# A Mamba scan stage: a ring of half buffers for dt, and small VectorE work moved to GpSimd

## The chip, the cores and the metric

The kernel runs on 8 cores of one Trainium2 chip, each with the same program on its own data. The metric is the device time in microseconds of the slowest core. Of a core the text names TensorE (PE in the profile), VectorE (DVE), ScalarE (ACT), GpSimd (POOL) and SyncE (SP); each works through its own instructions in order, and they wait for each other on semaphores.

## The reference

The whole computation is a chain: a Mamba mixer over an image (the change lies here), then a mixture of experts, a sweep of one-dimensional convolutions, and a spectral unit. Every core takes half of the output channels of one of four images; the Mamba part is done in full on each. An image is 4096 tokens of 128 channels. Two branches go through the same Mamba weights, the channels in their order and the channels regrouped, each over 256 inner channels with 16 states:

```
xi, z = x @ W_in.T                      # 256 inner channels each
u     = silu(causal_conv4(xi) + conv_b)
x_dbl = u @ W_x.T                       # the low-rank dt, B and C
dt    = softplus(x_dbl[dt] @ W_dt.T + b_dt)
A     = -exp(A_log)
step:   h = exp(dt_t[..., None] * A) * h + (dt_t * u_t)[..., None] * B_t[:, None, :]
        y_t = einsum('bdn,bn->bd', h, C_t)
out   = ((y + u * D_skip) * silu(z)) @ W_out.T
```

## The kernel before

The function `mamba_stage` treats the 4096 tokens in tiles of 512 and the two branches in turn, so there are 16 units U (4 pairs of tiles, the loop variable i, times q = 0 to 3; the branch is q % 2). While unit U is scanned, the inputs of unit V = U + 1 are prepared, so that V's work stands scattered over the steps n = 0 to 31 of U. The place of everything is written out by hand: each engine has one program with the loop over n in it, and constants such as GATE_AT, TURN_DTU_AT or KEEP_B_AT say at which step an instruction is issued.

A unit has 256 x 16 sequences, 32 groups of 128 partitions. A group n belongs to states 4j to 4j + 3 (j = n // 8) and to a block k = n % 8 of 32 inner channels. Per group:

- ScalarE makes the decay exp(dt * A) (`make_decay`, L672) from `dt_rep`, in which each of the 8 blocks of 32 channels of dt stands four times over the partitions. It is four groups ahead in the program, and the 12 buffers of `decay` let it be further ahead.
- The injected term dtu * B is made as products `prod` of transposed dt * u with B, a quarter of the states at a time, by VectorE (`make_prod`, L757, two per quarter) and ScalarE (L662, eight per quarter). TensorE transposes the product back into PSUM (`make_inject`, L484), two groups ahead, into one of three buffers.
- VectorE does the scan over 512 tokens (`scan`, L779).
- GpSimd multiplies the scanned states by C (`weigh`, L883) in place. `h` has room for 16 groups. TensorE sums over the states (`add_up`, L499) for a batch of four groups, 12 steps behind; the first scan of a batch waits until the batch four before it was summed.
- The last column of each scanned group is the start of the same branch's next tile. VectorE copies it (`keep`, L768) for a batch of four groups at once, one scan after the batch, as a multiplication by a column `one` that lies in PSUM. The weighing of the batch waits for that copy (semaphore `carried`).

The preparation of V during U: TensorE does the order and convolution (`front_order`, `front_conv`), z (`front_z`, steps 5 and 6, L443), x_dbl and dt (`front_x`, `front_dt`); ScalarE the silus at step 4 (L599), between decays 8 and 9. Softplus is done as max(v, 0) + log(1 + exp(-|v|)), with a correction of the rounding in 1 + exp: `act_dt` and `act_exp` make `soft_pos` = max(v, 0) and e = exp(-|v|) in `front` (PSUM) and 1 + e in `dtu`; then

- `correct` (VectorE, L737, step 17): dt = (dtu - 1) - front, the rounding error of 1 + e with its sign turned;
- `act_ln` (ScalarE, L643, step 17): front = log(dtu);
- `subtract` (GpSimd, L866, after its weighing 12): dt = soft_pos - dt;
- `make_dt` (VectorE, L743, step 20): dt = dt + front; this raises `dt_ready`;
- `make_dtu` (GpSimd, L870, ahead of its weighing 16): dtu = dt * u.

TensorE then turns dtu (`turn_dtu`, L473, steps 22 and 23, the first ahead of the injection of scan 25 in its program), ScalarE copies the turned halves (`copy_dtu`, L650, steps 23 and 24), and with the product of step 25 VectorE starts on the next unit's injections.

SyncE has a program of its own (`spread_dt`): wait for `dt_ready`, store dt to memory (L401), wait until it is stored, then load it back into `dt_rep` as two halves of four blocks, four loads each (L408), one per 32 partitions. `dt_rep` has one buffer of 8 blocks, so that the first half waits for decay 27 of the running unit, its last reader, and the second half for decay 31. The decays n = 0 and 4 of the next unit wait for the loads of their half. Two other things wait for these: `out_proj` (TensorE, step 21) for `dt_ready`, since it overwrites `front`, and `turn_b` (step 22) for `carried`, since it overwrites the PSUM bank that holds `one`.

Of the kernel before, what the change touches and what calls it, by code (L numbers as in the profile page):

```python
# [15 lines left out]
ALU = mybir.AluOpType  # L16
# [282 lines left out]
HISTORY_AT = 10  # L299
DECAYS = 12  # L300
FIRST_CONV_AT = {0: (0, (0, 1)), 1: (0, (2, 3)), 2: (1, (0, 1)), 3: (1, (2, 3))}
# [12 lines left out]
def mamba_stage(nc, tag, consts, w, xh, dt_dram, c_dram):  # L314
# [8 lines left out]
    with ExitStack() as ctx:  # L323
# [8 lines left out]
        dt_rep = s.sb("dt_rep", [C, BLOCKS_OF_32, NT])  # L332
# [54 lines left out]
        one = held[:, TB * B_ROWS:TB * B_ROWS + 1]  # L387
# [9 lines left out]
        @block.sync  # L397
        def _(sp):
            def spread_dt(U, first=False):
                sp.wait_ge(dt_ready, U + 1)  # L400
                sp.dma_start(dt_dram.rearrange("(h c) t -> c h t", h=2), dt[:]).then_inc(dt_stored, 16)  # L401
                sp.wait_ge(dt_stored, 16 * U + 16)
                for g in range(2):
                    blocks = slice(HALF_BLOCKS * g, HALF_BLOCKS * (g + 1))
                    if not first:
                        sp.wait_ge(decayed, GROUPS * U - BLOCKS_OF_32 + HALF_BLOCKS * (g + 1))
                    for part in range(PARTS):
                        sp.dma_start(dt_rep[32 * part:32 * (part + 1), blocks],  # L408
                                     dt_dram.rearrange("(k c) t -> c k t", c=32)[:, blocks]).then_inc(
                            dt_loaded[g][part], 16)  # L410

            spread_dt(0, first=True)
            for i in range(PAIRS):
                for q in range(4):
                    if 4 * i + q + 1 < UNITS:
                        spread_dt(4 * i + q + 1)
            for g in range(2):
                for part in range(PARTS):
                    sp.wait_ge(dt_loaded[g][part], 16 * UNITS)

        @block.tensor
        def _(pe):
# [34 lines left out]
            def turn_b(V):  # L457
                pe.wait_ge(front_step, STEPS * V + 6)
                if V:
                    pe.wait_ge(prod_dve, DVE_PRODS * QUADS * V)  # L460
                    pe.wait_ge(carried, BATCHES * (V + 1) + KEEP_B_AT // PARTS)
                for t in range(TB):
                    mm = nc.tensor.transpose(b_held[:, t], x_dbl[0:B_ROWS, C * t:C * (t + 1)],
                                             consts["ident"][0:B_ROWS, 0:B_ROWS])
                mm.then_inc(b_turned, 1)
# [38 lines left out]
            def out_proj(U, V):  # L504
                pe.wait_ge(gated, U + 1)
                if V < UNITS:
                    pe.wait_ge(corrected, V + 1)
                    pe.wait_ge(dt_ready, V + 1)
                nc.tensor.matmul(front[:, 0], w["out"][:, 0], y[:, 0], start=True, stop=False)
                nc.tensor.matmul(front[:, 0], w["out"][:, 1], y[:, 1], start=False,  # L510
                                 stop=True).then_inc(out_ready, 1)
# [71 lines left out]
        def _(act):  # L583
# [57 lines left out]
            def act_ln(V):  # L641
                act.wait_ge(corrected, V + 1)
                nc.scalar.activation(front[:], dtu[:], ACT.Ln).then_inc(front_step, 1)  # L643
# [21 lines left out]
            def make_decay(U, n):  # L665
# [6 lines left out]
                nc.scalar.activation(decay[:, (GROUPS * U + n) % DECAYS], dt_rep[:, k], ACT.Exp,  # L672
# [59 lines left out]
        def _(dve):  # L732
# [7 lines left out]
            def make_dt(V):  # L740
                dve.wait_ge(less, V + 1)
                dve.wait_ge(front_step, STEPS * V + 13)
                nc.vector.tensor_tensor(dt[:], dt[:], front[:], ALU.add).then_inc(dt_ready, 1)  # L743

# [18 lines left out]

            def keep(U, b, v):

                dve.wait_ge(scanned, GROUPS * U + PARTS * (b + 1) + 8)
                at = state_at(U, PARTS * b)
                nc.vector.tensor_tensor(carry[:, v, PARTS * b:PARTS * (b + 1)], h[:, at:at + PARTS, NT - 1],  # L768
                                        one.to_broadcast([C, PARTS]), ALU.mult).then_inc(carried, 1)
# [52 lines left out]
            nc.vector.memset(one, 1.0)  # L822
# [4 lines left out]
            make_dt(0)  # L827
# [3 lines left out]
            for i in range(PAIRS):  # L831
                for q in range(4):
                    U, V = 4 * i + q, 4 * i + (q + 1)
                    vq, wq = (q + 1) % 4, (q + 2) % 4
                    for n in range(GROUPS):
                        scan(U, n, q % 2)
                        if n % PARTS == 0:
                            if n:
                                keep(U, n // PARTS - 1, q % 2)
                            elif U:  # L840
                                keep(U - 1, BATCHES - 1, (q - 1) % 2)
# [9 lines left out]
                        if n == 20 and V < UNITS:  # L851
                            make_dt(V)
# [5 lines left out]
            keep(U - 1, BATCHES - 1, 1)  # L858
# [4 lines left out]
        def _(pool):  # L863
# [3 lines left out]

            def make_dtu(V, q):
# [3 lines left out]
            def history(V, q):  # L872
                pool.wait_ge(front_step, STEPS * (V - 1) + 1)
                nc.gpsimd.tensor_copy(x_in[:, q % 2, q // 2, 0:HIST],
                                      x_in[:, q % 2, 1 - q // 2, NT:NT + HIST]).then_inc(hist_ready, 1)

# [14 lines left out]
            subtract(0)  # L891
            make_dtu(0, 0)
            for i in range(PAIRS):
                for q in range(4):
                    U, V = 4 * i + q, 4 * i + (q + 1)
                    for n in range(GROUPS):
                        if n == 16 and V < UNITS:
                            make_dtu(V, (q + 1) % 4)
                        weigh(U, n)
                        if n == HISTORY_AT and V + 1 < UNITS:  # L900
                            history(V + 1, (q + 2) % 4)
                        if n == 12 and V < UNITS:
                            subtract(V)
                        if n == 24 and q % 2 == 0:
# [1396 lines left out]
```

## Time and profile before

| | us |
|---|---|
| median of three runs | 2150.48 (2149.56 to 2150.95) |
| the profiled execution | 2154.04 |
| its span, on its slowest core (core 4) | 2152.0 |
| the span of the other cores | 2130.4 to 2149.1 |
| the scan stage on core 4, first scan to last | 75 to 928 |
| VectorE busy in the span | 1469.2 (68%) |
| GpSimd busy in the span | 800.5 (37%) |

The profile is of one execution. Busy time counts the instructions of an engine from start to end; neighbours overlap a little, so that the distance from start to start is what a queue pays. A wait is the idle time of an engine ahead of an instruction, put down to the semaphore that came last. The shares of the whole span mix this stage with the later ones, where VectorE and GpSimd have little to do; what follows is therefore cut to the stage, and mostly to the unit that starts at 452.4 us.

### The profile page before, as it was taken

The numbers are of one execution on the slowest core, as the hardware profiler recorded it, in microseconds if no ns is written. First come the engines' busy times: TensorE is split into PE (matmuls) and PEld (weight loads), VectorE is DVE, ScalarE is ACT, GpSimd is POOL, SyncE is SP. The second block draws the span as 40 slices with busy tenths as digits, with TensorE's granted clock in tenths as the row PEclk, the third lists the DMA queues.
The fourth block names the chain that finished last, engine by engine and source line by source line (L and its number), as shares of the span: only waits on it lengthen the run. The fifth ranks groups of instructions, "written<-read, shape, count | busy, mean of one in ns | idle before, by whom it ended". The sixth has DMA issues, their size and how long they took to land. (4 is left out here: it accounts for less than half of the span.)

```text
span 2152.0 us, 63105 instructions; the slowest of 8 cores (2130.4 to 2152.0 us)
## 1 busy us (share of the span) xinstructions
PE 1833.7 (85%) x27614; PEld 1191.2 (55%) x27614; DVE 1469.2 (68%) x2850; ACT 1039.3 (48%) x1615; POOL 800.5 (37%) x651
## 2 busy tenths in 40 slices
PE   6688888888888888778987899989999889999984
PEld 2344444444444444334456788878888556656652
DVE  3599999999999999956855544455555435544551
ACT  4689989999899988812121000051000234333440
POOL 0388888888888888830023100000022000000000
PEclk9799999999999999888988899999999989999996
DMA  2322222222222222230031020020000341222133
GB/s 71 88 68 72 70 70 70 70 69 70 70 70 70 70 70 70 49 112 1 0 104 42 3 67 4 4 47 4 4 4 4 74 144 42 59 81 57 47 67 96
DMA packets 88822, 121.03 MB, mean 56 GB/s; under 512 B 26305, under 2 KB 53185, under 8 KB 87362
## 3 DMA queue, kind: packets, MB, share of 16 engines
q1 hardware_dynamic: 68146, 87.37, 15.6%
q10 hardware_dynamic: 20400, 29.63, 4.9%
q8 instruction: 216, 3.54, 0.7%
q14 instruction: 60, 0.49, 0.1%
HBM read 96.00 MB, written 20.97 MB: 54 GB/s over the span
## 5 line engine op out<-in xcount | busy, mean ns | idle before, releaser
L883 POOL TENSOR_TENSOR mamba_h<-mamba_h,mamba_c_rep 128x512 f32<-128x512 f32 x512 | 636.4, 1278 | 129.2 <-DVE mamba_carry L768 128.5
L779 DVE TENSOR_TENSOR_SCAN mamba_h<-mamba_decay,mamba_carry,mamba_inject 128x512 f32<-128x512 f32 x512 | 628.4, 1266 | 38.5 <-ACT mamba_decay L672 31.7
L1369 PE MATMUL sweep_bank<-sweep_state,sweep_taps 128*128 128x64 bf16 x13500 | 456.9, 194 | 56.8 <-DVE sweep_state L1467 25.7
L1369 PEld LDWEIGHTS sweep_bank<-sweep_state,sweep_taps 128*128 128x128 bf16 x13500 | 425.8, 98 | 90.2 <-DVE sweep_state L1467 68.3
L484 PEld LDWEIGHTS mamba_inject<-sb_ident,mamba_prod 128*128 128x128 f32 x2048 | 248.4, 148 | 350.5 <-DVE mamba_h L779 225.7
L484 PE MATMUL mamba_inject<-sb_ident,mamba_prod 128*128 128x128 f32 x2048 | 328.8, 291 | 100.1 <-DVE mamba_h L779 88.0
L672 ACT ACTIVATE mamba_decay<-mamba_dt_rep,sb_a_log 128x512 f32<-128x512 f32 x512 | 350.7, 710 | 52.9 <-DMA mamba_dt_rep<-dt_kept 39.1
L1880 PE MATMUL spectral_product_bank<-spectral_x,sb_matrices 128*32 128x256 f32 x4096 | 264.0, 382 | 0.8 <-DVE spectral_x L2032 0.8
L662 ACT ACTIVATE mamba_prod<-mamba_dtu_t,mamba_b_t 128x256 f32<-128x256 f32 x512 | 234.7, 495 | 4.6 <-PE mamba_inject L484 4.1
L1467 DVE SCALAR_TENSOR_TENSOR sweep_state<-sweep_bank,wide 128x64 bf16<-128x64 f32 x250 | 60.1, 241 | 241.4 <-PE sweep_bank L1369 241.3
L499 PE MATMUL mamba_y_bank<-mamba_h,sb_sum_sel 128*32 128x512 f32 x1024 | 151.9, 669 | 6.1 <-POOL mamba_h L883 6.1
L757 DVE TENSOR_TENSOR mamba_prod<-mamba_dtu_t,mamba_held 128x1024 f32<-128x1024 f32 x128 | 153.0, 1196 | 5.0 <-ACT mamba_dtu_t L650 5.0
L1880 PEld LDWEIGHTS spectral_product_bank<-spectral_x,sb_matrices 128*32 128x32 f32 x4096 | 116.9, 111 | 62.4 <-issue 11.5
L1539 POOL TENSOR_TENSOR sweep_taps_rest<-sb_sweep,sweep_taps 128x1152 f32<-128x1152 f32 x4 | 9.5, 2378 | 377.1 <-ACT sweep_taps L1496 377.1
L435 PE MATMUL mamba_front<-mamba_x_in,sb_conv_w 128*128 128x512 f32 x256 | 134.4, 615 | 1.1 <-DVE sb_a_log L818 1.1
L1971 DVE COPY products<-spectral_product_bank 128x512 f32<-128x512 f32 x64 | 68.8, 1076 | 82.8 <-PE spectral_product_bank L1880 82.7
L1971 DVE COPY first_products<-spectral_product_bank 128x512 f32<-128x512 f32 x64 | 69.1, 1079 | 82.0 <-PE spectral_product_bank L1880 81.8
L2010 ACT ACTIVATE first_products<-spectral_product_bank 128x512 f32<-128x512 f32 x64 | 70.9, 1107 | 106.5 <-PE spectral_product_bank L1880 106.5
L2010 ACT ACTIVATE products<-spectral_product_bank 128x512 f32<-128x512 f32 x64 | 70.3, 1102 | 100.8 <-PE spectral_product_bank L1880 100.8
L204 ACT ACTIVATE norm_t_unused<-norm_t_bias 128x1 f32<-128x1 f32 x2 | 0.4, 203 | 245.1 <-DVE norm_t_bias L245 245.1
L1574 POOL TENSOR_TENSOR x_sb<-x_sb,wide 128x64 f32<-128x64 f32 x64 | 30.8, 482 | 236.5 <-DVEq L1460 134.1
L1490 ACT ACTIVATE sweep_phi<-sweep_phi_bank 128x512 f32<-128x512 f32 x2 | 1.2, 598 | 213.5 <-PE sweep_phi_bank L1345 213.5
(257 smaller groups left out, 2258.8 us busy)
## 6 DMA issues: line engine op xcount, KB each, us to landing
mamba_dt_rep<-dt_kept SPq DMA_DIRECT2D x128, 256.0 KB, 4.4
mamba_c_rep<-c_kept ACTq DMA_DIRECT2D x64, 256.0 KB, 3.6
dt_kept<-mamba_dt SPq DMA_DIRECT2D x16, 512.0 KB, 2.8
sweep_table<-in_forward SPq DMA_DIRECT2D x2, 3072.0 KB, 13.2
fwd<-in_forward ACTq DMA_DIRECT2D x16, 384.0 KB, 4.5
spectral_inv<-in_backward SPq DMA_DIRECT2D x16, 384.0 KB, 4.1
sweep_raw<-in_m_all SPq DMA_DIRECT2D x4, 1024.0 KB, 11.4
uhat<-products SPq DMA_DIRECT2D x3, 1024.0 KB, 7.1
```

The source lines that it names most:

```text
L435: mm = nc.tensor.matmul(front[:, half], conv_in[:, j, half * C:(half + 1) * C], x_in[:, q % 2, q // 2, j:j + NT], start=(j == 0), stop=(j ...
L484: mm = nc.tensor.transpose(inject[:, (GROUPS * U + n) % 3, C * t:C * (t + 1)], prod[:, j % 2, t, k].rearrange("p n c -> p (n c)"), consts[ ...
L499: mm = nc.tensor.matmul(y_bank[32 * k:32 * (k + 1), half], w["sum_sel"][:], h[:, state_at(U, PARTS * b + k)], start=False, stop=(j == QUAD ...
L662: nc.scalar.activation(prod[:, j % 2, t, :, part], dtu_by_32[:, t], ACT.Identity, scale=b_t[:, q % 2, t, n:n + 1]).then_inc(prod_act, 1)
L672: nc.scalar.activation(decay[:, (GROUPS * U + n) % DECAYS], dt_rep[:, k], ACT.Exp, scale=neg_a[:, n:n + 1]).then_inc(decayed, 1)
L757: nc.vector.tensor_tensor(prod[:, j % 2, t].rearrange("p k n c -> p n k c"), dtu_t[:, t].unsqueeze(1).to_broadcast(lanes).rearrange("p n ( ...
L779: nc.vector.tensor_tensor_scan(h[:, state_at(U, n)], decay[:, (GROUPS * U + n) % DECAYS], inject[:, (GROUPS * U + n) % 3], carry[:, v, n:n ...
L883: nc.gpsimd.tensor_tensor(h[:, at], h[:, at], c_rep[:, U % 2, j], ALU.mult).then_inc(weighed, 1)
L1369: mm = nc.tensor.matmul(out, taps[:, k % 2, q, j], state[:, slot, part, j:j + SIDE], start=False, stop=(part == 2 and j == KERNEL - 1))
L1880: mm = nc.tensor.matmul(product_bank[QS * tile:QS * (tile + 1), n % BANKS, e], matrices[:, EACH * m + e], x[:, g % 2, tile], start=True, s ...
L1971: copy(product[g % 2][:, :, EACH * m:EACH * (m + 1)].rearrange("q f e -> q e f"), product_bank[:, n % BANKS]).then_inc(kept, 1)
L2010: keep(act, lambda out, src: nc.scalar.activation(out, src, ACT.Copy), g, m, kept_act)
```

## The change

Three parts of `mamba_stage` are changed; what is computed is the same.

1. `dt_rep` becomes a ring of three half buffers of four blocks (it was two halves in one tile). The half g of unit U is the half number G = 2U + g and goes to buffer G % 3; its load waits for the last decay that read half G - 3. A first half thus waits for a unit that is long done, a second half for decay 27 of the running unit.
2. The last addition of softplus goes from VectorE to GpSimd. ScalarE writes the logarithm over its input in `dtu` (SBUF) instead of into `front` (PSUM), and GpSimd reads it there. GpSimd subtracts after its weighing 13 (it was 12), adds after weighing 14, and multiplies by u ahead of weighing 16, as before.
3. The copy of the last column (`keep`) goes from VectorE to GpSimd, right ahead of the weighing of its batch, as a plain copy; it no longer waits for one more scan. The column `one` goes away, and with it the wait of `turn_b`; `out_proj` no longer waits for `dt_ready`.

```diff
+MAKE_DTU_AT = 16
+DT_GROUPS = 3
-        dt_rep = s.sb("dt_rep", [C, BLOCKS_OF_32, NT])
+        dt_rep = s.sb("dt_rep", [C, DT_GROUPS, HALF_BLOCKS, NT])
...
                 for g in range(2):
                     blocks = slice(HALF_BLOCKS * g, HALF_BLOCKS * (g + 1))
-                    if not first:
-                        sp.wait_ge(decayed, GROUPS * U - BLOCKS_OF_32 + HALF_BLOCKS * (g + 1))
+                    G = 2 * U + g
+                    if G >= DT_GROUPS:
+                        last_unit, last_half = divmod(G - DT_GROUPS, 2)
+                        sp.wait_ge(decayed, GROUPS * (last_unit + 1) - BLOCKS_OF_32 + HALF_BLOCKS * (last_half + 1))
                     for part in range(PARTS):
-                        sp.dma_start(dt_rep[32 * part:32 * (part + 1), blocks],
+                        sp.dma_start(dt_rep[32 * part:32 * (part + 1), G % DT_GROUPS],
...
-                    pe.wait_ge(carried, BATCHES * (V + 1) + KEEP_B_AT // PARTS)
...
-                    pe.wait_ge(dt_ready, V + 1)
...
-                nc.scalar.activation(front[:], dtu[:], ACT.Ln).then_inc(front_step, 1)
+                nc.scalar.activation(dtu[:], dtu[:], ACT.Ln).then_inc(front_step, 1)
...
-                nc.scalar.activation(decay[:, (GROUPS * U + n) % DECAYS], dt_rep[:, k], ACT.Exp,
+                nc.scalar.activation(decay[:, (GROUPS * U + n) % DECAYS],
+                                     dt_rep[:, (2 * U + k // HALF_BLOCKS) % DT_GROUPS, k % HALF_BLOCKS], ACT.Exp,
...
-            def make_dt(V):
-                dve.wait_ge(less, V + 1)
-                dve.wait_ge(front_step, STEPS * V + 13)
-                nc.vector.tensor_tensor(dt[:], dt[:], front[:], ALU.add).then_inc(dt_ready, 1)
...
-            def keep(U, b, v):
-
-                dve.wait_ge(scanned, GROUPS * U + PARTS * (b + 1) + 8)
-                at = state_at(U, PARTS * b)
-                nc.vector.tensor_tensor(carry[:, v, PARTS * b:PARTS * (b + 1)], h[:, at:at + PARTS, NT - 1],
-                                        one.to_broadcast([C, PARTS]), ALU.mult).then_inc(carried, 1)
...
+            def make_dt(V):
+                pool.wait_ge(less, V + 1)
+                pool.wait_ge(front_step, STEPS * V + 13)
+                nc.gpsimd.tensor_tensor(dt[:], dt[:], dtu[:], ALU.add).then_inc(dt_ready, 1)
...
+            def keep(U, b, v):
+                pool.wait_ge(scanned, GROUPS * U + PARTS * (b + 1) + 8)
+                at = state_at(U, PARTS * b)
+                nc.gpsimd.tensor_copy(carry[:, v, PARTS * b:PARTS * (b + 1)],
+                                      h[:, at:at + PARTS, NT - 1]).then_inc(carried, 1)
...
                     for n in range(GROUPS):
-                        if n == 16 and V < UNITS:
+                        if n == MAKE_DTU_AT and V < UNITS:
                             make_dtu(V, (q + 1) % 4)
+                        if n % PARTS == 0:
+                            keep(U, n // PARTS, q % 2)
                         weigh(U, n)
...
-                        if n == 12 and V < UNITS:
+                        if n == 13 and V < UNITS:
                             subtract(V)
+                        if n == 14 and V < UNITS:
+                            make_dt(V)
```

## Rows read from the trace of the kernel before

**Rows 1.** Busy time by unit: engines, PE's granted clock, DMA share, GB/s.

```profile
131.60:185.10 53.50, 46.03 (x244) 23.91 (x244) 51.51 (x55) 48.33 (x83) 45.67 (x37) 0.94 0.28 70
...
398.30:452.50 54.20, 47.08 (x244) 24.85 (x244) 51.67 (x56) 48.34 (x83) 44.51 (x36) 0.91 0.28 69
452.50:504.80 52.30, 44.72 (x244) 22.89 (x243) 51.35 (x55) 48.33 (x83) 45.60 (x37) 0.97 0.28 70
...
826.70:880.50 53.80, 42.68 (x234) 21.69 (x232) 51.50 (x55) 47.53 (x82) 44.26 (x35) 0.94 0.28 70
```

**Rows 2.** Waits of VectorE, 131 to 928 us: us in total, times, longest.

```profile
DVE mamba_h L779 <- ACT mamba_decay L672: 19.5, 14, 1.9
DVE mamba_h L779 <- PE mamba_inject L484: 4.3, 7, 0.6
DVE mamba_skip L798 <- PE mamba_front L510: 2.7, 3, 1.6
DVE wide L798 <- PE mamba_front L510: 1.8, 3, 0.9
```

**Rows 3.** Waits of GpSimd, 131 to 928 us.

```profile
POOL mamba_h L883 <- DVE mamba_carry L768: 96.6, 48, 5.0
POOL mamba_dt L866 <- DVE mamba_dt L737: 28.2, 14, 2.2
```

**Rows 4.** Waits of ScalarE, 131 to 928 us.

```profile
ACT mamba_decay L672 <- DMA mamba_dt_rep<-dt_kept: 38.5, 22, 3.4
```

**Rows 5.** Timeline of VectorE: start us, us, engine, line, operation.

```profile
459.45 1.27 DVE L779 TENSOR_TENSOR_SCAN mamba_h<-mamba_decay,mamba_carry,mamba_inject 128x512 f32<-128x512 f32 x1
460.64 0.13 DVE L768 TENSOR_TENSOR mamba_carry<-mamba_h,mamba_held 128x4 f32<-128x4 f32 x1
460.69 4.79 DVE L779 TENSOR_TENSOR_SCAN mamba_h<-mamba_decay,mamba_carry,mamba_inject 128x512 f32<-128x512 f32 x4
...
466.48 1.28 DVE L779 TENSOR_TENSOR_SCAN mamba_h<-mamba_decay,mamba_carry,mamba_inject 128x512 f32<-128x512 f32 x1 [0.95 <-ACT mamba_decay L672]
...
481.75 1.22 DVE L737 SCALAR_TENSOR_TENSOR mamba_dt<-mamba_dtu,mamba_front 128x1024 f32<-128x1024 f32 x1
...
487.60 1.22 DVE L743 TENSOR_TENSOR mamba_dt<-mamba_dt,mamba_front 128x1024 f32<-128x1024 f32 x1
...
495.46 1.20 DVE L757 TENSOR_TENSOR mamba_prod<-mamba_dtu_t,mamba_held 128x1024 f32<-128x1024 f32 x1
```

**Rows 6.** Timeline of GpSimd, the same unit.

```profile
478.53 0.19 POOL L874 COPY mamba_x_in<-mamba_x_in 128x3 f32<-128x3 f32 x1
...
483.05 2.35 POOL L866 TENSOR_TENSOR mamba_dt<-mamba_soft_pos,mamba_dt 128x1024 f32<-128x1024 f32 x1 [1.86 <-DVE mamba_dt L737]
485.35 3.75 POOL L883 TENSOR_TENSOR mamba_h<-mamba_h,mamba_c_rep 128x512 f32<-128x512 f32 x3
489.05 2.37 POOL L870 TENSOR_TENSOR mamba_dtu<-mamba_dt,mamba_u 128x1024 f32<-128x1024 f32 x1
491.37 20.00 POOL L883 TENSOR_TENSOR mamba_h<-mamba_h,mamba_c_rep 128x512 f32<-128x512 f32 x16
```

**Rows 7.** Timeline of GpSimd in a later stage: an instruction behind its own.

```profile
1180.87 3.76 POOL L1560 TENSOR_TENSOR sweep_mix<-sweep_mix,sb_sigma 128x1024 f32<-128x1024 f32 x2
1184.70 4.66 POOL L1563 TENSOR_TENSOR sb_matrices<-sweep_mix 128x1024 f32<-128x1024 f32 x2
```

**Rows 8.** Timeline of ScalarE, the same unit as rows 5.

```profile
485.04 1.03 ACT L643 ACTIVATE mamba_front<-mamba_dtu 128x1024 f32<-128x1024 f32 x1
...
494.16 0.58 ACT L650 ACTIVATE mamba_dtu_t<-mamba_front 128x512 f32<-128x512 f32 x1
```

**Rows 9.** Timeline of TensorE, the same unit.

```profile
462.75 1.03 PE L443 MATMUL mamba_front<-mamba_x_in,sb_in 128*128 128x512 f32 x2
...
492.34 0.66 PE L473 MATMUL mamba_front<-sb_ident,mamba_dtu 128*128 128x128 f32 x4
```

**Rows 10.** All scans by line: duration ns min/median/max.

```profile
L779 DVE TENSOR_TENSOR_SCAN mamba_h<-mamba_decay,mamba_carry,mamba_inject x512: 1248/1272/1282, 75.2 to 927.1; 128x512 f32<-128x512 f32 x171
```

More of the change, by code:

```diff
@@ L386, in mamba_stage @@
         b_held = held[:, 0:TB * B_ROWS].rearrange("p (t r) -> p t r", t=TB)
-        one = held[:, TB * B_ROWS:TB * B_ROWS + 1]
         def state_at(U, n):
@@ L398, in _, with spread_dt @@
         def _(sp):
-            def spread_dt(U, first=False):
+            def spread_dt(U):
                 sp.wait_ge(dt_ready, U + 1)
@@ L404, in spread_dt @@
                     blocks = slice(HALF_BLOCKS * g, HALF_BLOCKS * (g + 1))
-                    if not first:
-                        sp.wait_ge(decayed, GROUPS * U - BLOCKS_OF_32 + HALF_BLOCKS * (g + 1))
+                    G = 2 * U + g
+                    if G >= DT_GROUPS:
+                        last_unit, last_half = divmod(G - DT_GROUPS, 2)
+                        sp.wait_ge(decayed, GROUPS * (last_unit + 1) - BLOCKS_OF_32 + HALF_BLOCKS * (last_half + 1))
                     for part in range(PARTS):
-                        sp.dma_start(dt_rep[32 * part:32 * (part + 1), blocks],
+                        sp.dma_start(dt_rep[32 * part:32 * (part + 1), G % DT_GROUPS],
                                      dt_dram.rearrange("(k c) t -> c k t", c=32)[:, blocks]).then_inc(
                             dt_loaded[g][part], 16)
-            spread_dt(0, first=True)
+            spread_dt(0)
             for i in range(PAIRS):
@@ L821, in _ @@
                 nc.vector.memset(z, 0.0)
-            nc.vector.memset(one, 1.0)
             nc.vector.memset(xh[:, 0:PAD], 0.0)
@@ L826, in _ @@
             correct(0, first=True)
-            make_dt(0)
             keep_b(0, 0)
@@ L836, in _ @@
                         scan(U, n, q % 2)
[L837 to L841, printed above, removed]
                         for a in DVE_STEPS[n % 8]:
@@ L850, in _ @@
                             correct(V)
-                        if n == 20 and V < UNITS:
-                            make_dt(V)
                         if n == 22:
@@ L857, in _ @@
             U = UNITS
-            keep(U - 1, BATCHES - 1, 1)
             end_gate(U, 0)
@@ L891, in _ @@
             subtract(0)
+            make_dt(0)
             make_dtu(0, 0)
```

## The prediction

> **What bounds the kernel now.** I read the busy shares in slices first: between about 75 and 928 us, the scan stage, VectorE is the only engine that is nearly never idle. So I cut the stage into its 16 units (one unit is 32 scans) and read the busy table by unit [rows 1]. The units 1 to 14 run from 131.6 to 880.5 us, 53.5 us each. In a quick one VectorE is busy 51.35 us of 52.3. The table of waits of VectorE over these 14 units [rows 2] adds up to 28.3 us, 2.0 per unit, so VectorE's own work sets a pace of 53.5 - 2.0 = 51.5 us. Most of the waiting, 19.5 us, is for the decay: once per unit, at scan 9. GpSimd waits 96.6 + 28.2 us [rows 3], 8.9 per unit: it has room. ScalarE waits 38.5 us for the spread dt [rows 4], 2.75 per unit, ahead of decays that VectorE needs only later.
>
> Below, c is the end of the `correct` instruction in the unit whose rows I follow: 481.75 + 1.22 = 482.97 [rows 5].
>
> **What leaves VectorE.** The last addition of softplus takes 1.22 us [rows 5]. Instructions overlap by about 0.1: four scans in a row take 4.79 us, of which the last is 1.27, so (4.79 - 1.27) / 3 = 1.17 from start to start. The addition is thus worth 1.13. The eight copies of the carry are nearly hidden in the pipeline: with one between them two scans start 460.69 - 459.45 = 1.24 us apart [rows 5], so a copy costs 0.07, and eight cost 0.5. Together 1.66 us: VectorE's own work falls to 49.8 us per unit.
>
> **What comes to GpSimd.** The addition has the shape of the subtraction: 2.35 us, and 2.30 until the next starts (483.05 to 485.35) [rows 6]. The trace has no carry copy on GpSimd. Nearest is its copy of three columns, 0.19 us [rows 6]; far above lies a weighing of 128x512, 1.25 us ((20.00 - 1.28) / 15) [rows 6]; below, a copy costs nothing where GpSimd would have waited for the scan anyhow. Four elements per row are nearest to three, so I take 0.19. Behind it the weighing now waits for GpSimd's own copy. An own wait shows where 1180.87 + 3.76 = 1184.63 is followed at 1184.70 [rows 7]: 0.07. So 0.26 per copy, 2.1 per unit. GpSimd's load is then 32 x 1.25 + 3 x 2.3 + 0.2 (history) + 0.6 (a store of a weighing's size in every second unit) + 2.1 = 49.8 us: no slack to waste, but under any pace that I arrive at.
>
> **The chain of dt.** This is what is late next. Today: subtraction c+0.08 to c+2.43, three weighings, multiplication by u from c+6.08 to c+8.45 (489.05 + 2.37) [rows 6]. After the change: subtraction until c+2.38 (start to start), one weighing 3.63, addition 5.93, one weighing 7.18, multiplication ending c+9.53. The subtraction is asked for one weighing later, which uses 1.25 of the 2.0 us (28.2 / 14) that GpSimd waits ahead of it [rows 3]; the logarithm ends at 485.04 + 1.03, c+3.1 [rows 8], before c+3.63, and that it goes to SBUF instead of PSUM costs nothing that this cover does not hide (without it, some 0.1 us). So dtu is 1.1 us later. Behind it stand the transposes of TensorE (first one at 492.34 [rows 9]) and ScalarE's two copies, the second ending at 494.16 + 0.58 [rows 8], 2.4 us after the first transpose began. TensorE, held at the first transpose, also holds the injection of scan 25. Now c + 9.53 + 0.1 + 2.4 = c+12.0, and VectorE's product can begin at about c+12.1. VectorE itself is sooner: it began that product at c+12.49 (495.46) [rows 5], and with 1.13 and two copies less it arrives at c+11.2. A new wait of 0.9 us per unit; between 0, if the product's inputs come 1 us quicker, and 2.2, if TensorE stands at its lower clock there and its transposes and injection take twice their 0.66.
>
> **The ring of half buffers.** It lets the four loads of a first half start when dt is stored, and those of the second half after decay 27 instead of 31. Loads, bytes and queue are unchanged. ScalarE's 2.75 us of waiting should go. How much of it reaches VectorE? The wait at scan 9 is the end of another chain: scan 4 (ends 460.72) frees the injection, then come the two z projections of TensorE, the last ending at 463.78 [rows 9], then a silu, a table load and the decay, and scan 9 starts at 466.48, after a wait of 0.95 [rows 5]. In that unit ScalarE was not late. An earlier ScalarE brings the mean of 1.4 (19.5 / 14) down to this 0.95, and not to nothing. Two carry copies less in that window let VectorE arrive 0.13 sooner, so 1.1 stays; gain 0.3. Bounds: 0 and 0.45. The other waits are (4.3 + 2.7 + 1.8) / 14 = 0.6 [rows 2]. They go with TensorE's clock: the unit at 398.3 has a granted clock of 0.91 and takes 54.2 us, that at 452.5 has 0.97 and takes 52.3 [rows 1]. I keep half of them, 0.3; the skip's share lies inside the wait for the product. TensorE's waits for carry and for dt that the diff drops gain nothing by themselves.
>
> The trace shows scans between 1248 and 1282 ns whatever GpSimd does beside them [rows 10], and weighings at an even 1.25 us from start to start under running scans [rows 6]: neither holds the other up. The Trainium skill (SBUF — State Buffer, section Who interferes with whom) says that VectorE and GpSimd share one port pair as an exclusive lock, and that a VectorE instruction with two SBUF inputs contends with a GpSimd instruction that reads SBUF. By that rule the added work would cost nothing while VectorE's second inputs stand in PSUM, and its full length if they did not; the even durations say the first. The second is rival 4.
>
> **Sum.** A unit: 49.8 + 1.1 + 0.9 + 0.3 = 52.1 us, 1.4 less than 53.5. Fifteen units (0 to 14) give 21.0. The last has no next unit; it gains the eight copies, 0.5. At the start, before the first scan, the addition is on the path with nothing beside it: 2.35 + 0.07 instead of 1.22, 1.2 lost. Together 20.3 us. The profiled execution took 2154.0 us (span 2152.0), 3.6 above the median of 2150.5; less 20.3 it would be 2133.7, and from the median **2130 us**, 0.95% faster.
>
> **Rivals.**
> 1. The dt chain is fully covered and the clock-bound waits vanish too: 49.8 + 1.1 = 50.9 per unit, 2.6 x 15 + 0.5 - 1.2 = 38 us gained, 2112 us. For it: GpSimd reaches the subtraction with time left. Against: the chain's lengths are fixed sums, 1.1 later against a VectorE that is 1.3 sooner.
> 2. The wait for dt takes the place of what left. If the product waits 2.2 instead of 0.9, the unit is 53.4 and the gain 0.1 x 15 - 0.7 = 1 us: 2150. For it: TensorE waits longer at the transposes, and where it idles the rows show lower clocks. Against: it has out_proj and an injection right ahead of them.
> 3. GpSimd becomes the bound, the slower side. Without copies it has 47.7 us per unit; at k per copy 47.7 + 8k. It decides from k = 0.55 (52.1), eats the whole gain at 0.73, and at the weighing's 1.25 it gives 57.7: 4.2 x 15 = 63 us slower, and 0.7 for the start less the last unit, 2214; at 0.85, 2166. For it: no row has a copy with such a stride on GpSimd, and a weighing waits behind every copy. Against: 0.19 for three columns.
> 4. The two engines lock each other out: 2.35 + 8 x 0.19 = 3.9 us per unit would come back on VectorE, 52.1 + 3.9 = 56.0, 2.5 x 15 = 38 us slower, 2189. Against: rows 10. This is the page's rule above in its costly case.
> 5. The ring does not move the loads, because storing dt ends no sooner than decay 27. Then the waits stay as they are, 0.3 for scan 9 and 0.3 of the rest: 0.6 x 15 = 9 us less gain, 2139.
>
> **How the numbers follow.** Forecast 0.55 (its own range 2118 to 2142), rival 1 0.15, rival 2 0.15, rival 3 0.07, rival 4 0.02, rival 5 0.06. A measurement here tells 0.2%, 4.3 us, from no change. Faster by more, under 2146.2: the forecast, rivals 1 and 5 (0.76) and 0.05 of rival 2 that ends short of 2.2: 0.81. Within: 0.09 of rival 2 and 0.01 of rival 3. Slower: the rest, 0.01 of rival 2 and 0.08 of rivals 3 and 4, together 0.09. The range from 2112 to 2148 leaves out some 0.05 below, the lower half of rival 1, and some 0.15 above, the upper half of rival 2 and rivals 3 and 4.
>
> **What would show it.** VectorE's lines without the addition and the carry copies, at unchanged scan lengths; a unit of about 52 us; in VectorE's waits one for scan 9 near 1.1, and a new one of about 0.9 at the product of step 25 or at scan 25; ScalarE's wait for the spread dt gone; GpSimd's copies at about 0.2 us with 0.07 behind; the multiplication by u ending near c+9.5. A unit of under 51 or over 53, GpSimd without idle time, or copies above half a microsecond would make me wrong.

## The result and the profile after

The changed kernel takes **2126.16 us** (median of 4 runs, 2123.40 to 2128.80), the kernel before 2150.02 us in the runs beside it (2146.23 to 2150.95). The ratio is 0.9892, 95% interval 0.9880 to 0.9905: faster by 1.1%, where 0.95% (2130 us) was predicted. The profiled execution took 2128.8 us with a span of 2127.0 us on core 0, 25.2 us less than the 2154.0 us of the profiled execution before. In some executions, of any of these kernels, the cores of one die show a lower granted clock and a longer time; ratios leave these out, and single units are read on a core of the other die.

The busy table by unit, changed kernel, core 0 (columns as in [rows 1]): a quick unit, a longer one, and, as the last row, a stretch inside the longer unit that is looked at below (TensorE's 6.8 us ahead of the `skip` instruction):

```profile
181.19:232.81 51.62, 44.50 (x244) 23.00 (x243) 49.92 (x47) 48.09 (x84) 48.01 (x45) 0.97 0.23 73
...
284.43:337.58 53.15, 45.91 (x244) 23.88 (x243) 49.87 (x46) 48.31 (x83) 49.04 (x45) 0.94 0.30 71
...
473.40:480.20 6.80, 6.71 (x20) 2.99 (x21) 4.68 (x5) 6.77 (x12) 6.80 (x5) 0.54 0.21 77
```

Unit by unit, the starts of scan 0 give a mean of 51.97 us for the units 1 to 14 (from 129.45 to 857.05), against 53.50 before; on the other seven cores it is 51.78 to 52.13, before 53.17 to 53.63. Over all eight cores the mean unit goes from 53.40 to 51.92 us, 1.48 less. Most units take 51.6 to 51.7 us, some 52.6 to 53.2. Fourteen units at 1.53 us are 21.4 of the 25.2 us; unit 0 (56.41 to 53.54) and the last one (47.78 to 46.45) give 4.2, and the first scan starts 0.7 later. VectorE's own work in a quick unit has gone from 51.35 [rows 1] to 49.9 us.

The waits, changed kernel, 131 to 910 us: of VectorE, which answer to [rows 2] (us in total, times, longest):

```profile
DVE mamba_h L769 <- ACT mamba_decay L673: 13.3, 14, 1.5
DVE wide L788 <- PE mamba_front L511: 8.3, 7, 2.3
DVE mamba_skip L788 <- PE mamba_front L511: 6.8, 7, 1.8
DVE mamba_b_t L744 <- PE mamba_held L465: 0.3, 1, 0.3
```

of GpSimd, which answer to [rows 3 and 7]:

```profile
POOL mamba_dt L846 <- DVE mamba_dt L739: 25.0, 14, 1.8
POOL mamba_carry L865 <- DVE mamba_h L769: 12.0, 17, 2.0
POOL mamba_h L874 <- POOL mamba_carry L865: 2.6, 15, 0.2
```

and of ScalarE and of SP's queue, the first of which answers to [rows 4]:

```profile
ACT mamba_decay L673 <- DMA mamba_dt_rep<-dt_kept: 10.5, 12, 1.6
```

```profile
SPq L411 <- DMA dt_kept<-mamba_dt: 36.8, 14, 2.9
...
SPq L411 <- ACT mamba_decay L673: 1.3, 3, 0.5
```

The same queue in the kernel before, 131 to 928 us:

```profile
SPq L408 <- ACT mamba_decay L672: 59.6, 14, 5.6
SPq L406 <- ACT mamba_decay L672: 54.1, 14, 4.0
```

Three things are to be seen. VectorE still waits 28.7 us, 2.05 per unit, as much as before; but 15.1 us of it, where [rows 2] have 4.5, stand at the `skip` instruction after scan 22 (its output is `wide` in one half of the units, `skip` in the other), where out_proj (L511) ends last. GpSimd's idle time is down from 8.9 to 2.8 us per unit. And SP's loads of the spread dt wait for the store of dt, and for decays 1.3 us in all instead of 113.7.

The lines of the moved work, changed kernel, grouped by line and form (busy us, mean ns, then the idle time ahead):

```profile
L769 DVE TENSOR_TENSOR_SCAN mamba_h<-mamba_decay,mamba_carry,mamba_inject 128x512 f32<-128x512 f32 x512 | 619.6, 1263 | 24.4 <-ACT mamba_decay L673 23.8 <-PE mamba_inject L486 0.7
...
L851 POOL TENSOR_TENSOR mamba_dt<-mamba_dt,mamba_dtu 128x1024 f32<-128x1024 f32 x16 | 37.8, 2363 | 0.1
...
L865 POOL COPY mamba_carry<-mamba_h 128x4 f32<-128x4 f32 x128 | 24.6, 192 | 37.2 <-DVE mamba_h L769 37.1
```

The addition takes 2.36 us on GpSimd, the carry copy 0.19, and the scans are no longer than in [rows 10].

The unit around `correct` on each engine, changed kernel; its end is c = 469.86 + 1.21 = 471.07. VectorE, which answers to [rows 5]:

```profile
454.72 1.28 DVE L769 TENSOR_TENSOR_SCAN mamba_h<-mamba_decay,mamba_carry,mamba_inject 128x512 f32<-128x512 f32 x1 [0.89 <-ACT mamba_decay L673]
...
469.86 1.21 DVE L739 SCALAR_TENSOR_TENSOR mamba_dt<-mamba_dtu,mamba_front 128x1024 f32<-128x1024 f32 x1
...
480.42 0.75 DVE L788 SCALAR_TENSOR_TENSOR wide<-mamba_x_in,sb_columns,mamba_front 128x512 f32<-128x512 f32 x1 [2.34 <-PE mamba_front L511]
...
484.75 1.20 DVE L754 TENSOR_TENSOR mamba_prod<-mamba_dtu_t,mamba_held 128x1024 f32<-128x1024 f32 x1
```

GpSimd, which answers to [rows 6]:

```profile
471.15 2.35 POOL L846 TENSOR_TENSOR mamba_dt<-mamba_soft_pos,mamba_dt 128x1024 f32<-128x1024 f32 x1 [1.71 <-DVE mamba_dt L739]
...
474.70 2.37 POOL L851 TENSOR_TENSOR mamba_dt<-mamba_dt,mamba_dtu 128x1024 f32<-128x1024 f32 x1
...
478.24 2.37 POOL L855 TENSOR_TENSOR mamba_dtu<-mamba_dt,mamba_u 128x1024 f32<-128x1024 f32 x1
```

TensorE, which answers to [rows 9]:

```profile
472.32 0.66 PE L486 MATMUL mamba_inject<-sb_ident,mamba_prod 128*128 128x128 f32 x4 [2.78 <-DVE mamba_h L769]
...
474.53 1.94 PE L501 MATMUL mamba_y_bank<-mamba_h,sb_sum_sel 128*32 128x512 f32 x8
476.40 1.12 PE L486 MATMUL mamba_inject<-sb_ident,mamba_prod 128*128 128x128 f32 x4
477.31 1.92 PE L510 MATMUL mamba_front<-mamba_y,sb_out_proj 128*128 128x512 f32 x2
479.02 1.36 PE L511 MATMUL mamba_front<-mamba_y,sb_out_proj 128*128 128x512 f32 x2
...
481.11 0.66 PE L475 MATMUL mamba_front<-sb_ident,mamba_dtu 128*128 128x128 f32 x4
```

and ScalarE, which answers to [rows 8]: two of the four products that end the last quarter, and the second copy of dtu.

```profile
478.71 0.89 ACT L663 ACTIVATE mamba_prod<-mamba_dtu_t,mamba_b_t 128x256 f32<-128x256 f32 x2
...
482.91 0.59 ACT L651 ACTIVATE mamba_dtu_t<-mamba_front 128x512 f32<-128x512 f32 x1
```

The multiplication by u ends at 480.61, c+9.54 (predicted c+9.53), the copies of dtu at 483.50, c+12.4 in this unit and c+11.98 in a quick one (predicted c+12.0), and the product starts at c+12.2 in a quick unit (predicted c+12.1), c+13.7 in this one. What made this unit late is in TensorE's rows: it stood 2.78 us, after which four transposes take 1.12 us instead of 0.66 and out_proj 1.92 + 1.36. The granted clock over 473.4 to 480.2 is 0.54, near the lower of the two levels (1.2 GHz of 2.4); VectorE waits 2.34 us for out_proj's end.

The gap by itself does not tell a late unit from a quick one. The quick unit at 181.19 has the same gap, and the same slow sums behind it, but its out_proj is quick again:

```profile
212.57 0.66 PE L486 MATMUL mamba_inject<-sb_ident,mamba_prod 128*128 128x128 f32 x4 [2.78 <-DVE mamba_h L769]
...
214.79 1.94 PE L501 MATMUL mamba_y_bank<-mamba_h,sb_sum_sel 128*32 128x512 f32 x8
...
217.23 1.02 PE L510 MATMUL mamba_front<-mamba_y,sb_out_proj 128*128 128x512 f32 x2
```

Its granted clock is 0.57 from 214.8 to 217.2 and 1.00 from there to 219.2. On core 0 the 2.78 us stand in each of the units 0 to 14; the lower clock behind them lasts longer in some, and why it does no run shows.

### The profile page after: what moved, and what is told of

It reads as the page before. It is cut to its first block and busy times, and to the rows that moved or that the text cites. A ratio compares the mean times of both kernels' runs of the same rounds, so it can differ in the third digit from the quotient of the medians.

```text
span 2127.0 us, 63103 instructions; the slowest of 8 cores (2104.2 to 2127.0 us)
## 1 busy us (share of the span) xinstructions
PE 1816.4 (85%) x27614; PEld 1181.8 (56%) x27614; DVE 1444.0 (68%) x2705; ACT 1039.8 (49%) x1615; POOL 858.7 (40%) x795
## 5 line engine op out<-in xcount | busy, mean ns | idle before, releaser
L769 DVE TENSOR_TENSOR_SCAN mamba_h<-mamba_decay,mamba_carry,mamba_inject 128x512 f32<-128x512 f32 x512 | 619.6, 1263 | 24.4 <-ACT mamba_decay L673 23.8
L486 PEld LDWEIGHTS mamba_inject<-sb_ident,mamba_prod 128*128 128x128 f32 x2048 | 242.5, 145 | 343.8 <-DVE mamba_h L769 228.2
```

The lines of the kernel that those rows point to most:

```text
L486: mm = nc.tensor.transpose(inject[:, (GROUPS * U + n) % 3, C * t:C * (t + 1)], prod[:, j % 2, t, k].rearrange("p n c -> p (n c)"), consts[ ...
L769: nc.vector.tensor_tensor_scan(h[:, state_at(U, n)], decay[:, (GROUPS * U + n) % DECAYS], inject[:, (GROUPS * U + n) % 3], carry[:, v, n:n ...
```

## The experiments

Each ratio is against the kernel before, run beside it on the same chip. Times of different chips are not comparable: the kernel before had medians of 2167.42, 2151.79 and 2159.29 us on the three that were used. "Mean unit" is that of the units 1 to 14, on core 0 unless all eight cores are named; "steady unit" is the period that most units share.

**The ring alone.** Before, with only this part of the change, and with it the new index in the loads, their waits and the decays:

```
-        dt_rep = s.sb("dt_rep", [C, BLOCKS_OF_32, NT])
+        dt_rep = s.sb("dt_rep", [C, DT_GROUPS, HALF_BLOCKS, NT])
...
```

> The kernel before with the ring of three half buffers alone; the addition and the carry copies stay on VectorE. My theory: ScalarE's wait for the spread dt (38.5 us over units 1 to 14) goes nearly to nothing, but VectorE gets only what was late because of it, the scan-9 wait from 1.4 down to about 0.95 per unit and some of the injection waits, 0.3 to 0.7 per unit: 5 to 10 us, ratio to before 0.995 to 0.998. Rival 'the ring is the change': all of VectorE's waiting goes (2.0 per unit, 30 us, ratio 0.986). Rival 'ScalarE's wait was free': ratio 0.999 to 1.001, scan-9 wait unchanged.

Measured: ratio 0.9945 (0.9932 to 0.9958); mean unit 52.34, steady 52.20. Waits of VectorE and of ScalarE, ring alone, 131 to 900 us:

```profile
DVE mamba_h L783 <- ACT mamba_decay L675: 10.8, 14, 0.8
```

```profile
ACT mamba_gate L602 <- PE mamba_front L446: 37.0, 28, 2.4
ACT mamba_decay L675 <- DMA mamba_dt_rep<-dt_kept: 9.2, 15, 1.4
```

On the other cores the mean is 52.33 to 52.50, where before had 53.17 to 53.63; over all eight it is 52.39 for 53.40. The ring alone takes off 1.0 us per unit, where the theory gave it 0.3 to 0.7. The wait at scan 9 falls from 19.5 [rows 2] to 10.8 us, and the waits for the injection have gone too. What is left of the wait at scan 9 ends with ScalarE waiting for the z projection (37.0 us of the gate).

**The change without the ring.** The same lines undone in the changed kernel.

> The changed kernel with the ring taken back to the two halves in one buffer. Theory: the scan-9 wait goes back up by 0.3 to 0.5 per unit, 5 to 10 us slower than the changed kernel, 2131 to 2136 us, ratio to before 0.991 to 0.9935. Rival 'the ring is the change': nearly all of the gain is lost, ratio 0.998 or more. Rival 'the faster VectorE reaches decay 4 of the next unit while it still waits for its load': more than 10 us slower, and a wait of VectorE for a decay at scan 4 to 8.

Measured: 2167.34 and 2168.68 us, with 2164.07 to 2171.89 for the kernel before; mean unit 53.54, over all eight cores 53.58. Nothing is left of the gain: the theory missed, and the rival that the ring is the change told the time. Waits of VectorE, of ScalarE and of SP's queue, changed kernel without the ring:

```profile
DVE mamba_h L766 <- ACT mamba_decay L671: 26.7, 14, 2.2
...
DVE mamba_h L766 <- PE mamba_inject L484: 6.1, 11, 0.7
```

```profile
ACT mamba_decay L671 <- DMA mamba_dt_rep<-dt_kept: 33.8, 18, 3.1
```

```profile
SPq L409 <- ACT mamba_decay L671: 58.2, 14, 5.0
SPq L407 <- ACT mamba_decay L671: 54.0, 14, 4.0
```

VectorE's waits sum to 49.0 us over the window (the two rows, 15.6 at `skip` and 0.6 at the copy of B), 3.5 per unit against 2.0 before: what its own work lost, it waits longer. So its own work alone did not set the pace of the kernel before. Of the 20.7 us that it waits more, 11.1 stand at `skip`, where the changed kernel waits too, and 7.2 at scan 9. The link that the ring cuts is in SP's rows: the loads of the spread dt wait 112 us for decays, 8 us per unit, ScalarE then waits for the loads, and scan 9 for a late decay. That the ring is needed for the gain is shown; that the loop behind it (decay, load of dt, decay, silu, scan) by itself holds the unit at 53.5 us is argued from these rows.

**The carry copies alone.** Before, with the copies of the carry on GpSimd, no ring.

> The kernel before with only the carry copies moved to GpSimd. Theory: 0.07 each off VectorE, of which the two ahead of scan 9 are eaten by its wait: 6 x 0.07 = 0.4 per unit, 6 us, ratio 0.997; GpSimd's copies at 0.19 us with 0.07 behind, and GpSimd still waits several us per unit. Rival 'the copies load GpSimd': dtu later, a new wait at the product of step 25, ratio 1.000 or more. Rival 'copies on VectorE cost their full 0.13': 1.06 per unit, 16 us, ratio 0.9925.

Measured: ratio 1.0014 (0.9981 to 1.0047), mean unit over all eight cores 53.40, as before. Waits of VectorE:

```profile
DVE mamba_h L770 <- ACT mamba_decay L670: 24.9, 14, 2.1
```

No gain, where the theory gave a small one: what the copies free, 0.4 us per unit, is waited for at scan 9 (19.5 before, 24.9 here). The rival's new wait at the product of step 25 is not there.

**Ring and carry copies, addition still on VectorE.**

> The kernel before with the ring and the carry copies on GpSimd, but the last addition of softplus still on VectorE; against the changed kernel only the move of the addition is undone. The three chains that end within 0.3 us of each other in the changed kernel (out_proj for the skip; ScalarE's products to c+8.5 and behind them injection 24, the turn of B, its copy at c+9.65; dtu's copies at c+12.0) hold the product of step 25 at c+12.2, where the ring alone has it at c+12.5 by VectorE's own work. Theory: of the addition's 1.13 us only about 0.15 per unit came out; this run has the product at c+12.35, a unit of 51.7 to 51.9, and is within 4 us of the changed kernel, ratio to before 0.988 to 0.992. Rival 'the addition's move gave its 1.13': 16 us slower than the changed kernel, ratio 0.996 to 0.998.

Measured: ratio 0.9847 (0.9793 to 0.9901); steady unit 51.78, the product of step 25 at c+12.37. Waits of VectorE:

```profile
...
DVE wide L793 <- PE mamba_front L511: 2.7, 4, 0.8
```

The steady unit of the whole change is 51.62, so moving the addition is worth 0.16 us per unit of the 1.13 that it takes off VectorE. The rest is waited for at `skip`: 2.7 us here, 15.1 with the addition moved, 0.89 per unit. Unit and product came as expected. The ratio is below the expected 0.988, but in time this run and the whole change can't be told apart: their intervals overlap, and the kernel before lay between 2151.76 and 2171.94 us on this chip. The mean units over all eight cores give the shares of the change: before 53.40, with the ring 52.39, with the copies as well 51.98, with the addition as well 51.92.

**`skip` one scan later.** In the changed kernel:

```
-                        if n == 22:
+                        if n == 23:
                             end_skip(i, U, q)
```

> The changed kernel with VectorE's skip addition one scan later (after scan 23 instead of 22). In the changed kernel VectorE waits 16 us there in 15 units for TensorE's out_proj. Theory of two chains side by side: the dt chain ends at c+12.1, so VectorE now meets it at scan 25 or at the product of step 25 and waits 0.7 to 0.9 there; gain 0.1 to 0.4 per unit, 2 to 6 us, 2120 to 2124 us. Rival 'out_proj alone was late, the dt chain is covered': the 1.08 per unit is gained, 15 us, 2110 us, and no new wait. Rival 'the skip is asked for by TensorE's second transposes': same time or slower.

Measured: ratio 0.9883 (0.9854 to 0.9911), units of 51.6 to 51.8, over all eight cores a mean of 51.73. Waits of VectorE:

```profile
DVE mamba_h L769 <- ACT mamba_decay L673: 12.6, 14, 1.0
DVE mamba_b_t L744 <- PE mamba_held L465: 8.8, 12, 0.8
```

The units of 52.6 to 53.2 go on this core, 0.3 us in the mean (0.2 over all eight), a gain of the size that the theory had; in time it can't be told from the changed kernel. The place was missed: the wait moves from `skip` not to scan 25 or the product but to the copy of B (L744), which still runs at c+9.65. In a quick unit, then, out_proj was not alone in holding VectorE.

**`skip` later and the multiplication by u one weighing sooner.** As above, with `MAKE_DTU_AT = 15`.

> The changed kernel with the skip one scan later and the multiplication by u right behind the addition. Theory: ScalarE's products still hold the copy of B at c+9.65 and scan 24 behind it, so the unit stays 51.6 to 51.7 as with the late skip alone, ratio 0.986 to 0.989; dtu's copies end at c+11.6 or a bit later and wait for nobody. Rival 'the dt chain sets the pace': 0.6 to 0.9 per unit less, 50.8 to 51.0, ratio 0.980 to 0.984.

Measured: ratio 0.9891 (0.9838 to 0.9944), steady unit 51.62 as without it, the product still at c+12.19, although the multiplication ends 1.1 us sooner. So dtu is not what the product waits for. The chain that ends at the same time runs elsewhere: ScalarE's last products of the quarter (c+8.5), the injection of scan 24 that TensorE holds for them, behind it the transposes of B (c+9.6), and the copy of B (c+9.65). Two of its rows, ScalarE and VectorE, in a unit with c = 159.08:

```profile
166.71 0.90 ACT L663 ACTIVATE mamba_prod<-mamba_dtu_t,mamba_b_t 128x256 f32<-128x256 f32 x2
```

```profile
168.73 0.22 DVE L744 COPY mamba_b_t<-mamba_held 128x64 f32<-128x64 f32 x1 [0.84 <-PE mamba_held L465]
```

That these products hold the copy is read from the order of the rows; no run made them sooner.

**out_proj three steps sooner.** In the changed kernel `if n == 21: out_proj` became `n == 18`, to put it into TensorE's idle gap.

> The changed kernel with TensorE's out_proj at step 18 instead of 21, where TensorE otherwise idles 2.8 us for scan 18. In the changed kernel VectorE waits about 1.05 per unit for out_proj at the skip; one scan later it waited for the same queue at the copy of B (0.65 to 0.8). Theory of two chains side by side: that wait goes, and the dt chain, which ends at c+12.1, now shows as a wait of 0.6 to 0.9 at scan 25 or at the product of step 25; unit 51.4 to 51.7, ratio to before 0.986 to 0.989. Rival 'only TensorE's queue was late': no new wait, unit 50.7, ratio 0.980 to 0.984.

Measured: 2158.83 us, ratio 1.0033 (1.0001 to 1.0065), by the ratios 1.4% behind the changed kernel; units from 51.6 to 54.6. Theory and rival both missed. Timeline of TensorE, this kernel:

```profile
473.27 1.10 PE L510 MATMUL mamba_front<-mamba_y,sb_out_proj 128*128 128x512 f32 x2 [1.68 <-DVE mamba_dt L739]
474.21 1.02 PE L511 MATMUL mamba_front<-mamba_y,sb_out_proj 128*128 128x512 f32 x2
...
481.75 1.09 PE L486 MATMUL mamba_inject<-sb_ident,mamba_prod 128*128 128x128 f32 x4 [3.24 <-ACT mamba_prod L663]
...
483.32 1.11 PE L475 MATMUL mamba_front<-sb_ident,mamba_dtu 128*128 128x128 f32 x4
```

out_proj itself now takes 1.10 + 1.02 us instead of 1.92 + 1.36, and `skip` waits no more. But the gap has moved: TensorE stands 3.24 us for ScalarE's product, and after it the transposes of B and dtu take 1.1 instead of 0.66, so the copies of dtu end at c+13.65. VectorE waits 16.1 us for the copy of B and 11.1 us for injections. The lower clock falls on one place or the other: on this core out_proj takes 1.95 us and the first transposes of dtu 1.11 in 11 of 15 units, and in the other four out_proj takes 2.8 to 3.6 us and these transposes 0.66.

Two more followed in the same direction. With the multiplication sooner as well (`MAKE_DTU_AT = 15`):

> As the run before, and the multiplication by u right behind the addition (ahead of weighing 15 instead of 16), so dtu ends at c+8.4 instead of c+9.5. Theory: both chains are shorter than VectorE's 11.2 now, so about 0.9 per unit comes back against the changed kernel, unit 50.7 to 51.0, ratio 0.980 to 0.985. Rival 'GpSimd's load is the pace by then' (49.8 without any wait): unit 51.3 or more, GpSimd without idle time. Rival 'the dt chain was covered': no difference to the run before.

Measured: ratio 1.0073 (1.0026 to 1.0120), units mixed between 51.6 and 54.6; dtu ended at c+8.42 as expected, the time did not follow (0.980 to 0.985 was expected). And with the z projection one step sooner too (`Z_AT = (4, 5)`, before (5, 6)):

> As the run before, and the z projections at steps 4 and 5 instead of 5 and 6. Theory: the wait at scan 9 is the chain from scan 4 over the z projections; anchored at scan 3 it is 1.2 us shorter and the wait of 1.0 per unit goes; VectorE's own work is 49.85 and GpSimd's 49.8, so the unit is 50.0 to 50.5 and the ratio 0.973 to 0.980. Rival 'ScalarE's own queue of silus and table loads sets scan 9': the wait stays, unit as in the run before. Rival 'GpSimd becomes the bound': unit 50.5 or more with VectorE waiting at the first scan of a batch or at the subtraction's product.

Measured: ratio 0.9965 (0.9930 to 0.9999), all units 52.9, where 50.0 to 50.5 was expected. The wait at scan 9 is down to 8.9 us over 15 units, from 15.1: shorter, but not gone as expected.

**More copies on GpSimd.** In the changed kernel, beside each carry copy:

```
+  for k in range(4):
+      nc.gpsimd.tensor_copy(spare[:, k], h[:, at:at + PARTS, NT - 1])
```

> The changed kernel with four more copies of the same four columns ahead of each carry copy, into a spare tile that nobody reads: GpSimd's load goes from 49.8 to 49.8 + 8 x 4 x 0.15 = 54.6 per unit. Theory: GpSimd is then the bound, unit 54.4 to 54.9, ratio to before 1.005 to 1.011, GpSimd's wait ahead of the subtraction gone. Rival 'GpSimd has more room than I reckon': unit 53 or less. Rival 'a small copy costs its full 0.19 and more in a row': unit 56 or more, ratio above 1.018.

Measured: ratio 0.9994 (0.9963 to 1.0026), mean unit 53.4 where 54.6 was expected. Waits of GpSimd, with the four copies:

```profile
POOL mamba_h L877 <- POOL mamba_carry L868: 2.6, 15, 0.2
POOL mamba_dt L847 <- DVE mamba_dt L740: 1.6, 2, 0.8
```

But for 1.6 us GpSimd waits for nothing but itself: it has become the bound, as rival 3 told it, only it needs 32 more copies per unit. The copies are cheaper than their 0.19 us: one starts 0.124 us after the other (the first of four at 466.56, the carry copy behind them at 467.06). 32 x 0.124 = 4.0 us on the 49.2 that it had (51.97 less 2.8 idle) make 53.2, and with the 0.3 that it still waits 53.5, near the 53.4 measured.

**`skip` later and the z projection one step sooner.** In the changed kernel `n == 23` for `skip` and `Z_AT = (4, 5)`.

> The changed kernel with the skip one scan later and the z projections at steps 4 and 5. Theory: the wait at scan 9 falls from 1.0 to 0.5 or 0.6, not to zero, since ScalarE's two table loads and four silus become the longer way; everything from scan 18 to the product of step 25 as with the late skip alone; unit 51.1 to 51.3, ratio 0.983 to 0.987. Rival 'the earlier projections only move TensorE's idle time and with it the lower clock': unit above 51.6.

Measured: **ratio 0.9755 (0.9701 to 0.9810)**, 2107.26 to 2129.09 us, better than expected. The changed kernel was not run beside it, so the two are compared by their units. The busy table by unit and the waits of VectorE, this kernel, core 0:

```profile
177.40:228.26 50.86, 44.59 (x244) 23.25 (x243) 49.90 (x47) 47.78 (x83) 47.99 (x45) 0.97 0.31 74
```

```profile
DVE mamba_b_t L744 <- PE mamba_held L465: 8.8, 12, 0.8
```

Every unit on this core takes 50.9 us, with VectorE's work unchanged at 49.9; over all eight cores the mean is 50.93, 1.0 less than the changed kernel's 51.92. Of this the later `skip` gave 0.2 and the sooner z projections 0.8 (51.73 to 50.93). The decay's row is gone from VectorE's waits: the wait at scan 9 sums to 2.6 us over 15 units, from 15.1, and is 0.13 from unit 1 on, where 0.5 to 0.6 was expected. It was TensorE's z projections, not the decay itself, that held that scan.

**Five places at once.** As above, with `MAKE_DTU_AT = 15`, `TURN_B_AT = 23` and `KEEP_B_AT = 24`.

> All three chains shortened: skip after scan 23, multiplication by u ahead of weighing 15, the turn of B at step 23 behind the first turn of dtu, its copy after scan 24, and the z projections at steps 4 and 5. Theory: scan 24 waits for injection 24 only, the product of step 25 begins at c+11.4 to 11.7 instead of 12.2, the wait at scan 9 is 0.5; unit 50.4 to 50.8, ratio to before 0.977 to 0.983. Rival 'GpSimd's load of 49.8 holds the pace': VectorE waits at scans for sums that GpSimd is late with, unit 51 or more. Rival 'TensorE falls to its lower clock in the new gap before the first turn': unit 51.6 or more and an injection wait at scan 25.

Measured: ratio 0.9789 (0.9728 to 0.9851). Steady unit 50.66, inside what was expected, but the mean on core 0 is 51.04, over all eight cores 50.89: the copy of B no longer waits, and the injection does instead, which is no gain in time over two places. The product starts at c+11.96, later than the 11.4 to 11.7 expected. Waits of VectorE:

```profile
DVE mamba_h L769 <- PE mamba_inject L486: 7.4, 12, 1.0
```

## Why the prediction was right, and where a step of it failed

**The sum.** A unit was forecast at 52.1 and took 51.97; with the ends the sum was 20.3 us. The medians differ by 23.9, the profiled executions by 25.2. The size of the gain was right, its parts were not all.

**What leaves VectorE** held: 49.8 forecast, 49.9 in the quick unit's row. **What comes to GpSimd** held: a copy 0.19 (192 ns), the addition 2.36; the own wait behind a copy is 0.08 (466.86 to 466.94 in the unit shown), 2.6 us over the window. GpSimd's load comes out at 49.2 for the 49.8 forecast. It still waits 1.8 us per unit ahead of the subtraction, though that is asked for one weighing later: I had 0.75 left there.

**The chain of dt** had its times right, to 0.02 us at the multiplication and to 0.1 at the product, but not its meaning. The wait that I placed at the product of step 25 (0.9) came ahead of it: 1.08 us per unit at `skip`, (8.3 + 6.8) / 14. I had noted that TensorE's clock could be late there and put it at the transposes of dtu; it was late one place earlier, at the summing matmuls and out_proj in front of them. Taking that wait away ends in the copy of B, held by ScalarE's products, and a quicker dtu moves neither. Three chains end within some 0.3 us of each other there, and I had followed one. That the product starts at the time I named is thus partly luck.

**The ring** is the step that failed. I gave it 0.6 us per unit (0.3 at scan 9, 0.3 elsewhere) and the moved work 0.8 net, by the reading that VectorE bounds the kernel. Over all eight cores the ring alone gave 1.0; the moved work without the ring gave nothing (without the ring, and copies alone), and on top of the ring 0.5. Of that the copies gave 0.4, nearly the 0.5 that they take off VectorE; the addition, 1.13 less a wait of 0.9 in my sum, gave 0.06, or 0.16 in the steady unit, as the wait at `skip` took nearly all of it. My bound of 0.45 for the ring at scan 9 was too small: I read one quick unit and took its 0.95 as the floor of the other chain; the ring alone goes down to 10.8 / 14 = 0.77, which is 0.62 gained there. The two errors, 0.4 too little for the ring and 0.3 too much for the moved work, nearly cancelled: that the sum came out is luck. The row to be read was [rows 2] together with [rows 4]: an engine that still waits 2.0 us per unit, 1.4 of them at the same scan in every unit, does not set the pace by its work alone. Here the work taken from it came back as waiting, the copies' at that scan, the addition's mostly at `skip`.

**The other waits**: 0.3 forecast for the clock-bound ones beside scan 9 and the product. They are 0.3 us in total, 0.02 per unit; what the lower clock costs VectorE is inside the wait at `skip`, which I had as part of the product's.

**The ends.** The start was to lose 1.2 us: the first scan is at 75.9 us after and 75.2 before, but over the cores it lies between 71 and 77 in both, so this step is neither shown nor refuted. The last unit was to gain 0.5: it took 1.3 less in these two executions.

**The rivals.** Rival 5 fell by SP's rows: the loads start at the end of dt's store, and their wait for the decay is 1.3 us in all. Rival 4 fell: scans take 1263 ns and weighings 1278 ns, beside 1266 and 1278 before. With it the costly reading of the rule that I took from the Trainium skill (SBUF — State Buffer, Who interferes with whom) has no place here. Rival 3 was real as a mechanism and far off at 0.19 us a copy; it decides with some 32 more copies per unit. Rival 2's wait came at another place and at half its price; in one unit the price was reached (2.34 us). Rival 1's 50.9 per unit is what the two shifted places reach, 50.93, but by other waits: the one at scan 9, which it kept, is gone, and 0.63 at the copy of B, which it did not have, is there.

## What to carry to other kernels

Before work is moved off the engine that looks busiest, ask what its recurring wait is: if it waits once per round at the same instruction, trace what ends that wait back (here scan 9, its decay, the load of dt, an earlier decay) and cut that first, for until then the freed time may only lengthen the waits. Here the ring alone gave 1.0 us per unit, the moved work alone nothing, both together 1.5. When several chains end within a few tenths of a microsecond of each other, list them all; two one-step shifts chosen by such a list took another 1.0 us off the unit, two thirds of what the whole change gave, and 0.8 of it came from the chain that ended the recurring wait. The ratio fell further, from 0.9892 to 0.9755, but the two kernels were not run beside each other; 1.0 us per unit accounts for about half of that fall, and the rest is not shown to come from the shifts.

## What the runs showed of the hardware that was not expected

Filling a gap of TensorE with matmuls did not do away with the gap, as another engine set the pace. With out_proj three steps sooner, TensorE's idle 2.78 us right behind `correct` became 1.68 us there and 3.24 us that end at c+8.6. The granted clock over the 6.3 us from there (481.7 to 488.0) was 0.59, four transposes took 1.1 us instead of 0.66, and units went from 51.6 to as much as 54.6 us, though no instruction had been added. In a unit of the same run in which out_proj itself ran at the lower clock (3.07 us; 0.61 granted over 370.0 to 373.3), the later gap was 2.37 us, the transposes took 0.66 at a granted clock of 1.00 (378.5 to 384.8), and the unit stayed at 51.6.

Small copies on GpSimd, issued one after the other, cost less than their length: copies of 128x4, each shown as 0.19 us, start 0.124 us apart.
